# Splitting three pieces of MLP weights before, rather than after, the read of an output product, in a four-layer kernel

## The chip, the cores and the metric

The kernel runs on one core of one Trainium2 chip. The metric is the device time of one launch in microseconds; a run of the kernel before is given as the median of three. All times in the profile are microseconds from the start of the profiled span unless marked ns.

## What is computed

The input is 32 sequences of 32 tokens of width 256. Four layers follow one another. Layers 0, 2 and 3 are adapters whose weights are picked per sequence by a role; layer 1 is attention followed by two gelu MLPs, and it is the one that matters here:

```
attn_out  = softmax(x Wq (x Wk)^T * scale) (x Wv) Wp + bp
cms_out   = gelu(attn_out @ cW1 + cb1) @ cW2 + cb2 + one_hot(target_codes)
modifier  = gelu(concat(attn_out, cms_out) @ mW1 + mb1) @ mW2 + mb2
x         = clip(x + cms_out + modifier, 0, 1)
```

cW1 is 256x1024, cW2 1024x256, mW1 512x1024 and mW2 1024x256, all float32.

## The kernel before

**Two halves, four phases.** The 1024 tokens are handled as two halves of 512 columns. An MLP has a hidden part of 8 tiles (128 rows of the 1024) and an output part. Phase 0 is the first MLP (cW1, cW2) on half 0, phase 1 the same on half 1, phases 2 and 3 are the second MLP (mW1, mW2) on halves 0 and 1. In the step names `("hidden", phase, j)` is tile j and `("outer", phase, part)` the output product; below, "tile 1.2" is `("hidden", 1, 2)`. In phases 0 and 1 TensorE issues 48 matmuls of 512 columns for the eight hidden tiles (6 each) and 48 for the output product.

**Split precision.** Each float32 operand is kept as a high part and a low part, and `split_matmul` (L638, its three matmuls are L640, L641 and L642) adds high x high, high x low and low x high. So each weight is split by VectorE once it has come from memory, and each gelu tile is made twice by ScalarE (`g_full` at L1034, `g_h` at L1037) and then split by VectorE (`g_l` at L1412, which subtracts `g_h` from `g_full`).

**Weights.** They come in ten pieces of 512 KB: 0 and 1 are cW1, 2 and 3 cW2, 4 to 7 mW1, 8 and 9 mW2. A piece is loaded by SyncE's DMA queue (L551) into one of three `stage` buffers, piece p into buffer (p + 2) mod 3, and `weights(p)` on VectorE (L1246) splits it with a cast (L1257, the high part) and a subtraction (L1258, the low part). A buffer is refilled when its piece is split: the queue waits for `w_ready`, which counts split pieces.

```
                elif p > 2:
                    sp.wait_ge(w_ready, p - STAGE + 1)
                sp.dma_start(view(slot), src).then_inc(stage_in[slot], 16)
```

Pieces 4 to 7 are first read by TensorE in phase 2 (`pe.wait_ge(w_ready, 8)` in `hidden`).

**Order.** Every engine walks the same hand-written list, `plan()`, and executes those steps that concern it, in that order. No step is reordered at run time. So the place of `("weights", p)` in the list sets only where VectorE does the split, and through `w_ready` when SyncE's queue may load a later piece.

**The gelu ring.** Hidden tiles of phases 0 to 2 go through three PSUM banks (bank 2 + j mod 3). TensorE may overwrite a bank once ScalarE has made `g_h` from it (semaphore `g_high`), so tile 1.5 waits for tile 1.2's `g_h` and tile 1.7 for tile 1.4's. `g_full` has two buffers, so ScalarE's tile n waits until VectorE has made `g_l` of tile n - 2:

```
                if n >= 2:
                    act.wait_ge(g_ready, n - 1)
                act.activation(g_full[n % 2][:, 0:width], bank[b][:, 0:width], ACT.Gelu, bias=bias)
```

**Around the output product.** `("outer", 0, 0)` on VectorE waits for TensorE's sums of phase 0 and reads them into `cms_full` (L1427, two halves m = 0 and 1), then makes `cms_l` (L1433) from `cms_full` and `cms_h`. ScalarE makes `cms_h` (L1046) between the two, ahead of its gelu tiles of phase 1, and GpSimd adds `cms_full` into `x1T` (L1551). TensorE doesn't wait for any of this before its hidden tiles of phase 1, which use other banks; it needs `cms_h` and `cms_l` in phase 2 only.

Of the kernel before, what the change touches and what calls it, by code (L numbers as in the profile page):

```python
# [115 lines left out]
def plan():  # L116

    return [
        ("warm", 10), ("fold_transpose", 0), ("fold_transpose", 1), ("warm", 3), ("order",), ("pick_vecs",),
        ("fold_transpose", 2), ("spread",), ("fold", 0, 0), ("first_hot",), ("fold", 0, 1), ("fold_low", 0),  # L120
        ("fold", 1, 0), ("chunk_vecs",), ("vectors",), ("sort_rest",), ("load", 0, 0), ("fold", 1, 1),
        ("load", 0, 1), ("fold_low", 1), ("down", 0, 0), ("down", 0, 1), ("load", 0, 2), ("sort_codes",),
        ("up", 0, 0), ("up", 0, 1), ("center", 0, 0), ("load", 0, 3), ("rest",), ("down", 0, 2), ("load", 0, 6),
        ("down", 0, 3), ("center", 0, 1), ("up", 0, 2), ("late_biases",), ("turn", 0, 0), ("center", 0, 2),
        ("up", 0, 3), ("load", 0, 7), ("seq_vecs",), ("turn", 0, 1), ("weights", 0, 0), ("center", 0, 3),
        ("load", 0, 4), ("down", 0, 6), ("down", 0, 7), ("turn", 0, 2), ("up", 0, 6), ("up", 0, 7), ("turn", 0, 3),
        ("center", 0, 6), ("split", 0, 0), ("load", 0, 5), ("down", 0, 4), ("center", 0, 7), ("token_tables",),
        ("turn", 0, 6), ("down", 0, 5), ("project", 0, 0), ("weights", 0, 1), ("turn", 0, 7), ("up", 0, 4),
        ("project", 0, 1), ("split", 1, 0), ("center", 0, 4), ("up", 0, 5), ("turn", 0, 4),
        ("center", 0, 5), ("scores", 0), ("values", 0, 0), ("probs", 0), ("values", 0, 1), ("turn", 0, 5),  # L130
        ("split", 1, 1), ("codes",), ("weights", 1), ("mix", 0), ("weights", 2), ("project", 1, 0), ("project", 1, 1),
        ("values", 1, 0), ("scores", 1), ("probs", 1), ("values", 1, 1), ("hidden", 0, 0), ("hidden", 0, 1),
        ("hidden", 0, 2), ("hidden", 0, 3), ("hidden", 0, 4), ("weights", 3), ("mix", 1), ("hidden", 0, 5),
        ("hidden", 0, 6), ("hidden", 0, 7), ("weights", 4), ("outer", 0, 0), ("weights", 5), ("hidden", 1, 0),
        ("hidden", 1, 1), ("weights", 6), ("hidden", 1, 2), ("hidden", 1, 3), ("hidden", 1, 4), ("weights", 7),
        ("hidden", 1, 5), ("hidden", 1, 6), ("hidden", 1, 7), ("outer", 1, 0), ("weights", 8), ("hidden", 2, 0),
        ("hidden", 2, 1), ("hidden", 2, 2), ("hidden", 2, 3), ("weights", 9), ("hidden", 2, 4), ("hidden", 2, 5),
        ("hidden", 2, 6), ("hidden", 2, 7), ("outer", 2, 0), ("load", 2, 0), ("load", 2, 1), ("hidden", 3, 0),
        ("down", 2, 0), ("down", 2, 1), ("hidden", 3, 1), ("load", 2, 2), ("up", 2, 0), ("center", 2, 0),
        ("hidden", 3, 2), ("hidden", 3, 3), ("up", 2, 1), ("turn", 2, 0), ("center", 2, 1), ("hidden", 3, 4),  # L140
        ("load", 2, 3), ("down", 3, 0), ("down", 2, 2), ("turn", 2, 1), ("hidden", 3, 5), ("down", 2, 3),
        ("down", 3, 1), ("outer", 3, 0), ("hidden", 3, 6), ("up", 2, 2), ("center", 2, 2), ("up", 2, 3),
        ("hidden", 3, 7), ("outer", 3, 1), ("up", 3, 0), ("close", 3, 0), ("turn", 2, 2), ("outer", 3, 2),
        ("up", 3, 1), ("outer", 3, 3), ("down", 3, 2), ("center", 2, 3), ("outer", 3, 4), ("load", 2, 4),
        ("close", 3, 1), ("finish", 3, 0), ("load", 2, 5), ("down", 2, 4), ("up", 3, 2), ("outer", 3, 5),
        ("up", 2, 4), ("center", 2, 4), ("finish", 3, 1), ("turn", 2, 3), ("close", 3, 2), ("finish", 3, 2),
        ("outer", 3, 6), ("down", 2, 5), ("outer", 3, 7), ("down", 3, 3), ("load", 2, 6), ("load", 2, 7),
        ("turn", 2, 4), ("up", 2, 5), ("up", 3, 3), ("center", 2, 5), ("down", 2, 6), ("down", 2, 7),
        ("close", 3, 3), ("up", 2, 6), ("turn", 2, 5), ("up", 2, 7), ("finish", 3, 3), ("down", 3, 4),
        ("center", 2, 6), ("center", 2, 7), ("down", 3, 5), ("up", 3, 4), ("turn", 2, 6), ("close", 3, 4),  # L150
        ("finish", 3, 4), ("turn", 2, 7), ("up", 3, 5), ("down", 3, 6), ("close", 3, 5), ("down", 3, 7),
        ("finish", 3, 5), ("up", 3, 6), ("close", 3, 6), ("up", 3, 7), ("finish", 3, 6), ("close", 3, 7),
        ("finish", 3, 7),
    ]


def build(nc, a, out):

    steps = plan()
    with ExitStack() as ctx:  # L160
        at = [(nc.sbuf_base + 31) // 32 * 32]
# [1415 lines left out]
```

## Time and profile before

| what | us |
|---|---|
| median of three runs | 195.59 |
| lowest and highest | 195.21, 195.64 |
| the profiled execution's own time | 195.45 |
| its span in the profile | 193.7 |
| TensorE busy in the span | 184.1 |
| VectorE, ScalarE, GpSimd busy | 114.3, 80.8, 42.1 |

The profiled execution's time is 1.75 us more than its span. A matmul's busy time is its pipelined duration, and consecutive matmuls overlap, so TensorE's pace is read from the distance between starts rather than from durations. In the timelines a row gives the start, the duration, the engine, the line, and what is written and read; a bracket holds the idle time before the instruction and what ended it. A window's row gives TensorE, weight loads, VectorE, ScalarE and GpSimd busy time, then the granted TensorE clock, the busy share of the DMA engines and GB/s.

### The profile page before, as it was taken

What the parts mean: (1) busy time and instruction counts of PE and PEld (TensorE: products, weight loads), DVE (VectorE), ACT (ScalarE), POOL (GpSimd) and SP (SyncE); (2) the same over time, 40 slices, a digit from 0 to 9 for tenths busy, and PEclk for the clock granted to TensorE, in tenths of its full rate; (3) what the DMA queues carried; (4) which work ended last, traced back from release to release, by engine and by line L of the source; (5) the groups of instructions that cost most, each with busy time, mean ns of one, the idle gap of its engine ahead of it and who ended that gap; (6) DMA issues with size and microseconds to landing.
All of it is one profiled execution on the core that took longest, in us unless ns stands there. A gap on an engine that the chain in (4) does not pass through costs nothing.

```text
span 193.7 us, 3157 instructions
## 1 busy us (share of the span) xinstructions
PE 184.1 (95%) x1031; PEld 157.8 (81%) x1031; DVE 114.3 (59%) x283; ACT 80.8 (42%) x164; POOL 42.1 (22%) x72
## 2 busy tenths in 40 slices
PE   7979999999999999999999999999999999999980
PEld 7858787979888888778888888888888989999860
DVE  2986998799658608982193522041432136558983
ACT  0733764643798206672045544003445333222340
POOL 8474667100000006000140000000100013226431
PEclk9999999999999999999999999999999999999996
DMA  3778589993301130330000060000100003442122
GB/s 103 235 215 277 162 272 270 279 307 125 108 0 46 68 108 0 108 112 0 0 0 3 0 193 24 0 0 5 54 0 0 3 0 108 123 127 69 41 61 77
DMA packets 18874, 17.83 MB, mean 92 GB/s; under 512 B 2145, under 2 KB 17322, under 8 KB 18858
## 3 DMA queue, kind: packets, MB, share of 16 engines
q1 hardware_dynamic: 17008, 14.79, 24.8%
q0 software_dynamic: 928, 2.11, 4.1%
q10 hardware_dynamic: 922, 0.73, 1.2%
q8 instruction: 8, 0.13, 0.3%
q14 instruction: 8, 0.07, 0.1%
HBM read 16.58 MB, written 1.05 MB: 91 GB/s over the span
## 4 chain that ended last, share of the span: by engine, by line
PE 78%; DVE 11%; DMA 5%; issue 2%; ACT 1%; POOL 1%; ACTq 0%; DVEq 0%
PE bank L640 20%; PE bank L641 19%; PE bank L642 19%; PE bank L752 5%; PE bank L768 5%; DMA stage<-in_L_cond_Wq 2%; PE bank L745 2%; DMA x_tok<-in_x,from_row_i 2%; PE bank L821 2%; PE bank L808 2%; PE bank L778 1%; DVE yA L1331 1%; PE bank L747 1%; DVE yB L1350 1%; DVE cms_l L1433 1%
## 5 line engine op out<-in xcount | busy, mean ns | idle before, releaser
L1412 DVE TENSOR_TENSOR g_l<-g_full,g_h 128x512 fp32r<-128x512 f32 x32 | 21.8, 691 | 36.1 <-ACT g_h L1037 36.0
L1034 ACT ACTIVATE g_full<-bank,vecs 128x512 f32<-128x512 f32 x32 | 22.1, 691 | 43.4 <-PE bank L642 40.4
L1524 POOL TENSOR_TENSOR mvA<-mvA,power 128x1 f32<-128x1 f32 x16 | 9.4, 588 | 70.6 <-DVE mvA L1267 70.6
L1037 ACT ACTIVATE g_h<-bank,vecs 128x512 fp32r<-128x512 f32 x32 | 22.0, 687 | 0.0
L1551 POOL TENSOR_TENSOR x1T<-x1T,cms_full 128x512 f32<-128x512 f32 x4 | 6.0, 1498 | 57.2 <-DVE cms_full L1427 57.2
L640 PE MATMUL bank<-g_h,mw_h 128*128 128x256 f32 (+1 forms) x48 | 16.0, 334 | 0.0
L642 PE MATMUL bank<-g_h,mw_l 128*128 128x256 f32 (+1 forms) x48 | 15.3, 318 | 0.0
L641 PE MATMUL bank<-g_l,mw_h 128*128 128x256 f32 (+1 forms) x48 | 15.3, 318 | 0.0
L640 PE MATMUL bank<-ao_h,mw_h 128*128 128x512 f32 x32 | 13.2, 411 | 0.0
L640 PE MATMUL bank<-ao_h,cw_h 128*128 128x512 f32 x32 | 12.8, 400 | 0.1
L642 PE MATMUL bank<-ao_h,mw_l 128*128 128x512 f32 x32 | 12.5, 391 | 0.0
L641 PE MATMUL bank<-ao_l,mw_h 128*128 128x512 f32 x32 | 12.5, 391 | 0.0
L642 PE MATMUL bank<-cms_h,mw_l 128*128 128x512 f32 x32 | 12.5, 390 | 0.0
L642 PE MATMUL bank<-ao_h,cw_l 128*128 128x512 f32 x32 | 12.5, 390 | 0.0
L640 PE MATMUL bank<-cms_h,mw_h 128*128 128x512 f32 x32 | 12.5, 390 | 0.0
L641 PE MATMUL bank<-ao_l,cw_h 128*128 128x512 f32 x32 | 12.5, 390 | 0.0
L640 PE MATMUL bank<-g_h,cw_h 128*128 128x512 f32 x32 | 12.5, 390 | 0.0
L642 PE MATMUL bank<-g_h,cw_l 128*128 128x512 f32 x32 | 12.5, 390 | 0.0
L641 PE MATMUL bank<-cms_l,mw_h 128*128 128x512 f32 x32 | 12.5, 389 | 0.0
L641 PE MATMUL bank<-g_l,cw_h 128*128 128x512 f32 x32 | 12.5, 389 | 0.0
L1331 DVE TENSOR_SCALAR yA<-bank,mvA 128x256 f32<-128x256 f32 x16 | 8.6, 541 | 3.1 <-POOL mvA L1524 3.0
L1427 DVE TENSOR_TENSOR cms_full<-bank,target 128x512 f32<-128x512 f32 x4 | 2.8, 692 | 12.9 <-PE bank L642 12.9
(265 smaller groups left out, 441.5 us busy)
## 6 DMA issues: line engine op xcount, KB each, us to landing
stage<-in_L_cond_mW SPq DMA_DIRECT2D x6, 512.0 KB, 3.3
stage<-in_L_cond_cW SPq DMA_DIRECT2D x4, 512.0 KB, 5.8
wdA<-in_L_cond_W_down SPq DMA_DIRECT2D x14, 128.0 KB, 3.8
wuA<-in_L_cond_W_up SPq DMA_DIRECT2D x14, 128.0 KB, 3.8
wdB<-in_L_cond_W_down SPq DMA_DIRECT2D x12, 128.0 KB, 3.3
wuB<-in_L_cond_W_up SPq DMA_DIRECT2D x12, 128.0 KB, 3.2
wd_last<-in_L_cond_W_down SPq DMA_DIRECT2D x4, 128.0 KB, 2.3
wu_last<-in_L_cond_W_up SPq DMA_DIRECT2D x4, 128.0 KB, 2.3
```

The costliest lines, as they stand in the source:

```text
L640: pe.matmul(dst, w[0], x[0], start=first, stop=False)
L641: pe.matmul(dst, w[0], x[1], start=False, stop=False)
L642: return pe.matmul(dst, w[1], x[0], start=False, stop=last)
L745: pe.matmul(bank[b][:, m * P:(m + 1) * P], x[:, m, :], ident[:, :], start=(m == 0), stop=False, is_transpose=True, skip_group_check=True)
L752: mm = pe.matmul(bank[b][:, D + part * P:D + (part + 1) * P], wd[:, k, :], x[:, k, :], start=False, stop=(k == KD - 1), skip_group_check=True)
L768: mm = pe.matmul(dst, h[:, part, :], wu[:, :], start=False, stop=(part == len(turns) - 1), skip_group_check=True)
L1034: act.activation(g_full[n % 2][:, 0:width], bank[b][:, 0:width], ACT.Gelu, bias=bias)
L1037: act.activation(g[0][:, j, 0:width], bank[b][:, 0:width], ACT.Gelu, bias=bias).then_inc(g_high, 1)
L1331: dve.tensor_scalar(yA[k][:, :], bank[chain_bank(layer, c)][:, 0:D], mvA[:, k, 0:1], mvA[:, k, 2:3], ALU.subtract, ALU.mult).then_inc(norm ...
L1412: dve.tensor_tensor(g[1][:, j, 0:width], g_full[n % 2][:, 0:width], g[0][:, j, 0:width].bitcast(F32), ALU.subtract).then_inc(g_ready, 1)
L1524: pool.tensor_tensor(mv[:, k, 2:3], mv[:, k, 1:2], power[:, :], ALU.pow).then_inc(done, 1)
L1551: pool.tensor_tensor(half, half, cms_full[:, m, :], ALU.add).then_inc(sum_ready, 1)
```

## The change

In `plan()` the steps `("weights", 5)`, `("weights", 6)` and `("weights", 7)` move. Before, piece 5 came right after `("outer", 0, 0)` and ahead of tile 1.0, piece 6 after tile 1.1 and piece 7 after tile 1.4. Now all three stand right after `("weights", 4)` and in front of `("outer", 0, 0)`. Only VectorE executes `weights` steps; the other engines' own orders are the same as before. SyncE's queue has the same order too, but its waits for `w_ready` refer to the splits that moved.

```
-        ("hidden", 0, 6), ("hidden", 0, 7), ("weights", 4), ("outer", 0, 0), ("weights", 5), ("hidden", 1, 0),
-        ("hidden", 1, 1), ("weights", 6), ("hidden", 1, 2), ("hidden", 1, 3), ("hidden", 1, 4), ("weights", 7),
+        ("hidden", 0, 6), ("hidden", 0, 7), ("weights", 4), ("weights", 5), ("weights", 6), ("weights", 7), ("outer", 0, 0), ("hidden", 1, 0),
+        ("hidden", 1, 1), ("hidden", 1, 2), ("hidden", 1, 3), ("hidden", 1, 4),
         ("hidden", 1, 5), ("hidden", 1, 6), ("hidden", 1, 7), ("outer", 1, 0), ("weights", 8), ("hidden", 2, 0),
```

## Rows read from the trace of the kernel before

**Rows 1.** The page: the span, and busy time by engine.

```profile
span 193.7 us, 3157 instructions
...
PE 184.1 (95%) x1031; PEld 157.8 (81%) x1031; DVE 114.3 (59%) x283; ACT 80.8 (42%) x164; POOL 42.1 (22%) x72
```

**Rows 2.** Waits of TensorE's weight loads, 59 to 95, then 95 to the end.

```profile
PEld bank L640 <- ACT g_h L1037: 1.0, 2, 0.5
...
PEld bank L768 <- ACT hB L947: 0.4, 1, 0.4
```

**Rows 3.** Timeline of TensorE, single matmuls.

```profile
62.95 0.39 PE L640 MATMUL bank<-g_h,cw_h 128*128 128x512 f32 x1
...
73.83 0.39 PE L640 MATMUL bank<-ao_h,cw_h 128*128 128x512 f32 x1
...
80.41 0.39 PE L642 MATMUL bank<-ao_h,cw_l 128*128 128x512 f32 x1
80.91 0.50 PE L640 MATMUL bank<-ao_h,cw_h 128*128 128x512 f32 x1
...
83.56 0.39 PE L642 MATMUL bank<-ao_h,cw_l 128*128 128x512 f32 x1
83.98 0.50 PE L640 MATMUL bank<-ao_h,cw_h 128*128 128x512 f32 x1
...
85.47 0.40 PE L640 MATMUL bank<-g_h,cw_h 128*128 128x512 f32 x1
```

**Rows 4.** Timeline of ScalarE, gelu tiles of phase 1.

```profile
76.75 0.69 ACT L1034 ACTIVATE g_full<-bank,vecs 128x512 f32<-128x512 f32 x1
77.34 0.68 ACT L1037 ACTIVATE g_h<-bank,vecs 128x512 fp32r<-128x512 f32 x1
79.59 0.69 ACT L1034 ACTIVATE g_full<-bank,vecs 128x512 f32<-128x512 f32 x1 [1.57 <-DVE g_l L1412]
...
82.66 0.69 ACT L1034 ACTIVATE g_full<-bank,vecs 128x512 f32<-128x512 f32 x1 [0.65 <-PE bank L642]
```

**Rows 5.** Timeline of VectorE, from the split of piece 4 on.

```profile
65.89 1.23 DVE L1258 TENSOR_TENSOR mw_l<-stage,mw_h 128x1024 fp32r<-128x1024 f32 x1
72.67 0.69 DVE L1427 TENSOR_TENSOR cms_full<-bank,target 128x512 f32<-128x512 f32 x1 [5.56 <-PE bank L642]
74.03 0.69 DVE L1427 TENSOR_TENSOR cms_full<-bank,target 128x512 f32<-128x512 f32 x1 [0.67 <-PE bank L642]
74.64 2.39 DVE L1433 TENSOR_TENSOR cms_l<-cms_full,cms_h 128x512 fp32r<-128x512 f32 x2
76.95 0.68 DVE L1257 CAST mw_h<-stage 128x1024 fp32r<-128x1024 f32 x1
...
78.81 1.29 DVE L1412 TENSOR_TENSOR g_l<-g_full,g_h 128x512 fp32r<-128x512 f32 x2
80.01 0.69 DVE L1257 CAST mw_h<-stage 128x1024 fp32r<-128x1024 f32 x1
...
81.88 1.29 DVE L1412 TENSOR_TENSOR g_l<-g_full,g_h 128x512 fp32r<-128x512 f32 x2
```

**Rows 6.** Issue of piece 7; landing of piece 7, mW1, all stage loads; one 0.25 us window.

```profile
67.14 0.33 SPq L551 DMA_DIRECT2D stage<-in_L_cond_mW  x1
...
DMA to landing us min/median/max: 3.1/3.1/3.1
...
DMA to landing us min/median/max: 3.1/3.3/3.3
...
DMA to landing us min/median/max: 3.0/3.5/8.4
...
70.00:70.25 0.25, 0.25 (x3) 0.21 (x2) 0.00 (x0) 0.00 (x0) 0.00 (x0) 1.00 0.00 0
```

**Rows 7.** Timeline: GpSimd's second addition, and the second `cms_l` beside it.

```profile
74.80 1.68 POOL L1551 TENSOR_TENSOR x1T<-x1T,cms_full 128x512 f32<-128x512 f32 x1
...
75.41 1.62 DVE L1433 TENSOR_TENSOR cms_l<-cms_full,cms_h 128x512 fp32r<-128x512 f32 x1
```

## The prediction

> **What bounds the kernel now.** I read the page's busy times first: TensorE is busy for 184.1 of 193.7 us, and VectorE only for 114.3 [rows 1]. So VectorE's work matters only where TensorE ends up waiting for it. The waits of TensorE come next. In the stretch of the change, from 59 to 95, its weight loads waited twice, 1.0 us in all, both times for ScalarE's `g_h` [rows 2]. From 95 to the end the longest wait of the same view is 0.4 us, in the tail, and nothing in between is of that size [rows 2]. So from the end of phase 1 on TensorE runs without a hole until the last adapter windows: a microsecond gained in phase 1 should move everything behind it.
>
> The timelines then say who makes `g_h` late. TensorE starts tile 1.0 at 73.83, stops after 80.41, goes on with tile 1.5 at 80.91, and stops a second time between 83.56 and tile 1.7 at 83.98 [rows 3]. By the bank ring these two wait for `g_h` of tiles 1.2 and 1.4.
>
> - ScalarE ended tile 1.1 at 77.34 + 0.68 = 78.02 and then stood for 1.57 us, waiting for VectorE's `g_l`, before it began tile 1.2 at 79.59 [rows 4]. What it waited for is `g_l` of tile 1.0, whose input was ready by 76.7 (tile 1.1's gelu follows at 76.75). VectorE was splitting piece 5, from 76.95 to 78.81 [rows 5].
> - Tile 1.4 began at 82.66 after 0.65 us of idling [rows 4]. The row names TensorE, but TensorE had issued that tile's last matmul at 80.41 [rows 3] and had long finished it. The other thing that this line waits for is `g_l` of tile 1.2, which VectorE began at 81.88, behind the split of piece 6 from 80.01 on [rows 5], and ended at about 82.57.
>
> Meanwhile VectorE had nothing to do from the end of piece 4's split, 65.89 + 1.23 = 67.12, to 72.67; the row shows 5.56 us of idling [rows 5], in which TensorE ran phase 0's output product. That hole is where the change puts its work.
>
> **The change part by part.**
>
> *Taken away from phase 1: three splits.* A split occupies VectorE from 76.95 to 78.81, 1.86 us [rows 5]; the next, of piece 6, occupies it from 80.01 to 81.88, 1.87 us. Without piece 5's split `g_l` of tile 1.0 starts right after `cms_l`, at 76.95, and is done by about 77.64 (0.69, the duration of a lone 128x512 VectorE operation [rows 5]). ScalarE then isn't held by it. TensorE issues tile 1.2's last matmul at 73.83 + 17 x 0.2266 = 77.68, and with its 0.39 us ScalarE can begin tile 1.2 at about 78.1 and end it 1.27 us later, the time from 76.75 to 78.02 that a tile takes [rows 4], at 79.4. TensorE wants that bank at 80.64, so 1.2 us of slack replace a wait. From there ScalarE needs 1.27 us per tile where TensorE takes 6 x 0.2266 = 1.36, so the slack doesn't shrink. Tile 1.4's wait goes by the same sum. Piece 7's split cost TensorE nothing: it fell in the time when the output product of phase 1 was already running.
>
> *What the two waits cost.* The straightforward comparison is 48 matmuls against 48 matmuls of the same shape. Phase 0's output product takes from 62.95 to 73.83, 10.88 us, or 0.2266 each. Phase 1's eight hidden tiles take from 73.83 to 85.47, 11.64 us [rows 3]. The excess is **0.76 us**, and that is the term I use. It is bounded from below by the two holes alone: (80.91 - 80.41 - 0.23) + (83.98 - 83.56 - 0.23) = 0.46 us; the rest is slower spacing right after a restart, which would have to stay for another reason. From above it is bounded by the 1.0 us that the waits view gives, which counts some normal spacing with it.
>
> *Added in front of the output product's read: the same three splits.* Three splits back to back are 3 x 1.86 = 5.58 us. From the moment when VectorE could go on after piece 4's split, 5.56 us before 72.67, they end at 72.69. The first read of the product begins 0.02 us late, and the second, at 74.03, isn't touched, because it waits for TensorE. I take the cost as zero. Its bounds: nothing below; above, the 5.56 us hole could be missed by some tenths if semaphore turnarounds add up. That still costs nothing, since the first read may slip by 74.03 - 0.69 - 72.67 = 0.67 us before it delays the second, and TensorE has another 1.2 us of slack in the gelu ring behind it. Together VectorE may be 1.9 us late before TensorE loses anything.
>
> *Loads.* Pieces 5 and 6 are in early enough: the later of the two loads needs piece 3's split, which stands in the list in front of tile 0.5 and so four steps before piece 4's. Piece 7's load needs piece 4's split; it was issued at 67.14 and landed 3.1 us later, at 70.3 [rows 6]. It will be issued at the same time. VectorE comes to it after two splits, at 67.11 + 3.72 = 70.8. The margin is 0.5 us. SyncE's queue then issues piece 8 when piece 5 is split, at about 69.0, and piece 9 at about 70.9, instead of at 78.9 and 82.0. Traffic of piece 7 has ended by 70.0 (a busy share of 0.00 in the quarter of a microsecond after it [rows 6]), and piece 8's begins about 0.9 us after its issue, so they don't meet. Nothing else stands in that queue until piece 9 is split in phase 2, so moving them costs nothing.
>
> For this wait the Trainium skill speaks against the change. In "DMA: Bandwidth & Descriptors", section "Rules for kernel authors", it says to issue a DMA early and wait for it late, so that its fixed cost hides behind compute; the change waits for piece 7 half a microsecond after it lands and not some 14 us after. By the page's fit for another kind of queue (2.0 us fixed, then 436 GB/s) the estimate for 512 KB is 3.2 us, which the row's 3.1 bears out; by its note that memory access may take 2 us under high load it could be 5 us, landing at 72.3. Even then the first read comes at 74.2, and the sum stays what it is, by the slack above.
>
> *GpSimd beside `cms_l`.* The second `cms_l` took 1.62 us beside GpSimd's second addition, against 0.69 for a lone operation of its size [rows 5, 7]. The change moves neither by more than hundredths, but the order in which they start may flip. If GpSimd's second addition came ahead of both `cms_l`, both would follow it at 74.80 + 1.68 = 76.48 and end at about 77.9 instead of 77.03. `g_l` of tile 1.0 would be ready at 78.6, and ScalarE's tile 1.2 would start 0.5 us late; that stays inside the 1.2 us.
>
> The skill's page "SBUF — State Buffer" tells of such a lock: a VectorE instruction with two SBUF inputs and a GpSimd instruction that reads SBUF exclude each other, and the one that starts first holds the ports to its end. The rows agree with it, and by it the sum is still 0.76.
>
> **The sum.** The profiled execution took 195.45 us, of which 193.7 are span. Less 0.76 it becomes 194.69 (span 192.9). Its own time is 0.14 below the median of 195.59, so for the median I predict 195.59 - 0.76 = **194.83 us**, 0.39% faster. With the term's bounds: 194.6 to 195.1.
>
> **The rivals.**
>
> - *Only part of the wait goes.* Some other delay keeps one of the two holes open, say tile 1.7's: the gain is then 0.27 to 0.4 us and the time 195.2 to 195.3. For it: ScalarE has little to spare once it is late (1.27 against 1.36 us per tile). Against: the slack of 1.2 us just worked out.
> - *The gain is not passed on.* TensorE reaches phase 2 0.76 us earlier and is given it back later, because something there doesn't move with it. The time stays at 195.6. For it: about 100 us of other stages lie behind, and TensorE, VectorE and GpSimd alternate in the tail. Against: no wait of note in that stretch [rows 2], and I find no load or split there whose start doesn't itself hang on TensorE.
> - *Slower: piece 7 lands late.* The 14 loads into the stage buffers took 3.0 to 8.4 us, median 3.5 [rows 6]. VectorE now stands in front of the read of the product until piece 7 is in. Landing at 70.8 costs nothing, later than about 72.7 TensorE pays for each microsecond, and the whole is slower than before when it lands after 73.5 (6.3 us after issue), and by over 0.2% after 73.9. At 8.4 us it lands at 75.5; TensorE loses 2.8 us, and the time is 194.83 + 2.8 = 197.6. Against: the slow ones shared the queue with other loads, the four loads of mW1 landed within 3.1 to 3.3 [rows 6], and nothing shares the queue at 67.
>
> **How the numbers follow.** No difference of less than 0.2% (0.39 us) can be told from no change here. My forecast has 0.77; the part gain 0.09; no gain 0.09; slower 0.05. Of the forecast's 0.77 a small part, 0.04, falls under 0.39 us of gain by the lower bound and by the scatter between runs (0.43 us from lowest to highest); of the part gain nearly all does, and of "not passed on" all. So faster 0.75, within 0.2% 0.20, slower 0.05. The range: the forecast's own with scatter is 194.4 to 195.2; with the part gain in it, 194.4 to 195.4.
>
> **What would show it.** In the profile of the changed kernel: splits of pieces 4 to 7 back to back from 65.2 to about 72.7; the idle time before the first `cms_full` near zero rather than 5.56; no wait of TensorE's weight loads for `g_h` in phase 1; 48 matmuls from tile 1.0 to the start of the output product in 10.9 us rather than 11.64; span 192.9. It would be wrong if TensorE showed a new wait in phase 1 (then the stage load or the read of the product is the place to look), or if the start of phase 2 came 0.76 us earlier and the end did not.

## The result, and the profile after

| | before | after |
|---|---|---|
| median of 12 runs | 195.56 us | 194.75 us |
| lowest and highest | 194.92, 196.16 | 194.28, 195.07 |
| ratio, with its 95% interval | | 0.9953 (0.9934 to 0.9971) |
| span of the profiled execution | 193.7 us | 192.5 us |

The changed kernel is faster by 0.47% (0.29% to 0.66%), which is 0.92 us of 195.56, or 0.57 to 1.29; the two medians lie 0.81 us apart. Predicted were 0.76 us and 194.83.

The waits of TensorE's weight loads come first, from 59 to 95 and then from 95 to the end. In the first stretch the view of the changed kernel lists nothing at all, where the kernel before had 1.0 us for `g_h` [rows 2]; what is left of the second is the same as before:

```profile
PEld bank L768 <- ACT hB L947: 0.4, 1, 0.4
PEld bank L745 <- issue: 0.2, 1, 0.2
```

The timeline of TensorE, after; the first matmul of phase 0's output product, of tile 1.0, of phase 1's output product and of phase 2:

```profile
62.56 0.39 PE L640 MATMUL bank<-g_h,cw_h 128*128 128x512 f32 x1
...
73.44 0.39 PE L640 MATMUL bank<-ao_h,cw_h 128*128 128x512 f32 x1
...
84.32 0.39 PE L640 MATMUL bank<-g_h,cw_h 128*128 128x512 f32 x1
...
95.20 0.39 PE L640 MATMUL bank<-ao_h,mw_h 128*128 128x512 f32 x1
```

The three distances are each 10.88 us for 48 matmuls. The middle one, the hidden tiles of phase 1, was 11.64 us before [rows 3]. That is the change's whole effect: 0.76 us. The profiled spans differ by 1.2 us, because this execution was already 0.39 us ahead when it came to phase 0's output product (62.56 against 62.95), long before any instruction that moved. From there to the end the two traces take 193.7 - 62.95 = 130.75 and 192.5 - 62.56 = 129.94 us, 0.81 us less (spans are given to a tenth only).

The timeline of VectorE, after. To set a row beside one of before, add the 0.39 us:

```profile
65.50 1.23 DVE L1258 TENSOR_TENSOR mw_l<-stage,mw_h 128x1024 fp32r<-128x1024 f32 x1
66.65 0.68 DVE L1257 CAST mw_h<-stage 128x1024 fp32r<-128x1024 f32 x1
...
70.37 0.69 DVE L1257 CAST mw_h<-stage 128x1024 fp32r<-128x1024 f32 x1
71.09 1.23 DVE L1258 TENSOR_TENSOR mw_l<-stage,mw_h 128x1024 fp32r<-128x1024 f32 x1
72.28 0.69 DVE L1427 TENSOR_TENSOR cms_full<-bank,target 128x512 f32<-128x512 f32 x1
73.64 0.69 DVE L1427 TENSOR_TENSOR cms_full<-bank,target 128x512 f32<-128x512 f32 x1 [0.67 <-PE bank L642]
74.25 2.39 DVE L1433 TENSOR_TENSOR cms_l<-cms_full,cms_h 128x512 fp32r<-128x512 f32 x2
76.56 0.68 DVE L1412 TENSOR_TENSOR g_l<-g_full,g_h 128x512 fp32r<-128x512 f32 x1
```

Pieces 4 to 7 stand back to back, and the 5.56 us of idling in front of the first `cms_full` [rows 5] are gone. That read begins 1.16 us before tile 1.0's first matmul (73.44 - 72.28), as it did before (73.83 - 72.67): it isn't late by anything one can see. The `g_l` of tile 1.0 now follows `cms_l` directly.

ScalarE, after: its tiles 1.1 and 1.2. The 1.57 us of waiting in front of tile 1.2 [rows 4] are gone, the tiles follow TensorE every 1.36 us, and tile 1.2 is done at 78.31 + 0.68 = 78.99, 1.25 us before TensorE wants its bank at 80.24:

```profile
76.36 0.69 ACT L1034 ACTIVATE g_full<-bank,vecs 128x512 f32<-128x512 f32 x1
76.95 0.68 ACT L1037 ACTIVATE g_h<-bank,vecs 128x512 fp32r<-128x512 f32 x1
77.72 0.69 ACT L1034 ACTIVATE g_full<-bank,vecs 128x512 f32<-128x512 f32 x1
78.31 0.68 ACT L1037 ACTIVATE g_h<-bank,vecs 128x512 fp32r<-128x512 f32 x1
```

In the changed kernel the load of piece 7 was issued at 66.8 and landed 3.2 us later, at 70.0; its cast began at 70.37 without a wait on it.

### The profile page after: what moved, and what is told of

Same layout as the page of the kernel before. It is cut to its first block, busy times and chain, and to the rows that moved or that the text cites. A ratio compares the mean times of both kernels' runs of the same rounds, so it can differ in the third digit from the quotient of the medians.

```text
span 192.5 us, 3157 instructions
## 1 busy us (share of the span) xinstructions
PE 183.5 (95%) x1031; PEld 158.0 (82%) x1031; DVE 114.7 (60%) x283; ACT 81.1 (42%) x164; POOL 42.1 (22%) x72
## 4 chain that ended last, share of the span: by engine, by line
PE 82%; DVE 8%; DMA 4%; issue 2%; POOL 1%; ACT 0%; ACTq 0%; DVEq 0%
PE bank L640 21%; PE bank L641 20%; PE bank L642 20%; PE bank L752 5%; PE bank L768 5%; DMA stage<-in_L_cond_Wq 2%; PE bank L745 2%; PE bank L821 2%; DMA x_tok<-in_x,from_row_i 2%; PE bank L808 2%; PE bank L778 1%; DVE yA L1331 1%; PE bank L747 1%; DVE yB L1350 1%; DVE yB L1357 1%
## 5 line engine op out<-in xcount | busy, mean ns | idle before, releaser
L1046 ACT CAST cms_h<-cms_full 128x512 fp32r<-128x512 f32 x4 | 2.5, 622 | 19.3 <-PE bank L642 9.6
```

## How the experiments are compared

The ratios carry an interval of 0.2 to 0.4% to each side, which is as much as the change itself, so the traces decide. The time in which a kernel reaches phase 0's output product differs from execution to execution by up to 2.7 us for reasons that come before any edit. Therefore the table gives, beside the ratio, the 48 hidden matmuls of phase 1 (start of tile 1.0 to start of phase 1's output product) and the rest of the span from phase 0's output product on. All times are in us; a span is given to a tenth, so the last column is good to about 0.1. In the edits below, the lines of `plan()` are shortened to the steps around those that moved, and those of only5, late6 and alllate are shown against the kernel before.

| kernel | ratio to before (95%) | 48 hidden matmuls | phase 0's output product to the end |
|---|---|---|---|
| before | | 85.47 - 73.83 = 11.64 | 193.7 - 62.95 = 130.75 |
| the change | 0.9953 (0.9934 to 0.9971) | 84.32 - 73.44 = 10.88 | 192.5 - 62.56 = 129.94 |
| repeat: the change again | 0.9982 (0.9957 to 1.0006) | 84.74 - 73.86 = 10.88 | 192.9 - 62.98 = 129.92 |
| only5 | 0.9972 (0.9951 to 0.9993) | 85.79 - 74.91 = 10.88 | 194.0 - 64.03 = 129.97 |
| late6 | 0.9977 (0.9960 to 0.9993) | 84.90 - 73.58 = 11.32 | 193.1 - 62.70 = 130.40 |
| alllate | 0.9967 (0.9950 to 0.9985) | 87.00 - 76.12 = 10.88 | 195.2 - 65.24 = 129.96 |
| load7_late1 | 0.9976 (0.9952 to 1.0001) | 84.56 - 73.67 = 10.89 | 192.7 - 62.79 = 129.91 |
| load7_late2 | 1.0063 (1.0036 to 1.0089) | 88.02 - 75.42 = 12.60 | 196.2 - 64.54 = 131.66 |
| early89 | 0.9979 (0.9955 to 1.0002) | 84.42 - 73.55 = 10.87 | 192.6 - 62.66 = 129.94 |
| before_pool | 1.0061 (1.0035 to 1.0086) | 87.30 - 74.52 = 12.78 | 195.5 - 63.64 = 131.86 |
| late2_pool | 1.0076 (1.0039 to 1.0113) | 87.04 - 73.86 = 13.18 | 195.2 - 62.98 = 132.22 |
| before_quiet | 0.9963 (0.9945 to 0.9982) | 84.37 - 73.49 = 10.88 | 192.5 - 62.61 = 129.89 |
| late2_quiet | 1.0049 (1.0029 to 1.0069) | 86.40 - 73.99 = 12.41 | 194.6 - 63.11 = 131.49 |

In every row the last column goes up or down with the one before it, within 0.1 us: what TensorE loses in phase 1 is never won back, and what it wins is never given back.

The second measurement of the change gave 0.9982 with an interval that reaches 1.0006; the two intervals overlap, and 0.76 us is 0.39%, inside both. By its total time alone that second measurement would not tell the change from no change; its 48 matmuls do.

## Experiments: which split, and where it goes

**only5.** Piece 5 alone is moved.

```
-  ("weights", 4), ("outer", 0, 0), ("weights", 5), ("hidden", 1, 0),
+  ("weights", 4), ("weights", 5), ("outer", 0, 0), ("hidden", 1, 0),
```

> Only piece 5 moves in front of the read of half 0's output product; pieces 6 and 7 stay after tiles 1.1 and 1.4, as before. Theory A (piece 5's split makes the gelu tiles late, and once it is gone the 1.2 us of slack swallow piece 6's split): both holes of TensorE are gone, the 48 hidden matmuls of phase 1 take 10.9 us instead of 11.64, and the time is 0.76 us below before, about 194.8. In the trace the g_l of tile 1.2 comes some 0.4 us later than ScalarE wants it, and TensorE doesn't notice. Theory B (each hole belongs to its own piece, tile 1.5's to piece 5 and tile 1.7's to piece 6): one hole stays, the 48 matmuls take about 11.2 us, the time is 0.4 us below before, about 195.2.

The 48 matmuls took 10.88 us. Theory A holds against theory B: moving one split of 1.86 us is worth the whole gain. The timeline of ScalarE in this kernel shows piece 6's split still making the `g_l` of tile 1.2 late, so that tile 1.4 starts after 0.57 us of waiting; TensorE never notices:

```profile
80.55 0.69 ACT L1034 ACTIVATE g_full<-bank,vecs 128x512 f32<-128x512 f32 x1
...
82.38 0.69 ACT L1034 ACTIVATE g_full<-bank,vecs 128x512 f32<-128x512 f32 x1 [0.57 <-DVE g_l L1412]
```

**late6.** Piece 5 stays, pieces 6 and 7 go behind tile 1.7.

```
   ("outer", 0, 0), ("weights", 5), ("hidden", 1, 0), ("hidden", 1, 1),
-  ("weights", 6), ("hidden", 1, 2), ("hidden", 1, 3), ("hidden", 1, 4), ("weights", 7), ("hidden", 1, 5),
-  ("hidden", 1, 6), ("hidden", 1, 7), ("outer", 1, 0)
+  ("hidden", 1, 2), ("hidden", 1, 3), ("hidden", 1, 4), ("hidden", 1, 5), ("hidden", 1, 6), ("hidden", 1, 7),
+  ("weights", 6), ("weights", 7), ("outer", 1, 0)
```

> Piece 5 stays behind the read of half 0's output product, as before; pieces 6 and 7 are split after the g_l of tile 1.7 instead of among the tiles. Theory A and B agree on what is seen first: tile 1.5's hole of 0.27 to 0.38 us stays. By both, tile 1.7's hole should go, since piece 6 no longer delays the g_l of tile 1.2; the 48 matmuls take about 11.3 us, the time is 0.3 to 0.4 us below before, about 195.2. Theory C (both holes come from piece 5 alone, the second by ScalarE never catching up at 1.27 us per tile against 1.36): both holes stay and the time is that of before.

11.32 us: 0.44 above the clean 10.88, one wait in the stretch, and it is tile 1.5's. Theory C is out. The waits of TensorE's weight loads from 55 to 95, and the matmul behind the wait:

```profile
PEld bank L640 <- ACT g_h L1037: 0.5, 1, 0.5
```

```profile
80.65 0.50 PE L640 MATMUL bank<-ao_h,cw_h 128*128 128x512 f32 x1
```

Tile 1.5 was due at 73.58 + 30 x 0.2266 = 80.38 and began at 80.65, 0.27 us late; the other 0.17 us are slower spacing of the matmuls behind the wait. Taken with only5: piece 6 made a hole only where piece 5's split had already made the tiles late.

The timeline of ScalarE also shows how it catches up. Its tiles 1.2, 1.3 and 1.4 begin 1.16 and 1.14 us apart, while TensorE takes 1.36 us per tile:

```profile
79.33 0.69 ACT L1034 ACTIVATE g_full<-bank,vecs 128x512 f32<-128x512 f32 x1 [1.57 <-DVE g_l L1412]
...
80.49 0.69 ACT L1034 ACTIVATE g_full<-bank,vecs 128x512 f32<-128x512 f32 x1
...
81.63 0.70 ACT L1034 ACTIVATE g_full<-bank,vecs 128x512 f32<-128x512 f32 x1
```

**alllate.** All three go behind tile 1.7.

```
-  ("outer", 0, 0), ("weights", 5), ("hidden", 1, 0), ("hidden", 1, 1), ("weights", 6), ("hidden", 1, 2),
+  ("outer", 0, 0), ("hidden", 1, 0), ("hidden", 1, 1), ("hidden", 1, 2),
...
+  ("hidden", 1, 7), ("weights", 5), ("weights", 6), ("weights", 7), ("outer", 1, 0),
```

> Pieces 5, 6 and 7 are all split after the g_l of tile 1.7, in front of the read of half 1's output product. If what matters is only that they are gone from among the gelu tiles, this gains as much as the change: no hole, 48 matmuls in 10.9 us, 0.76 us below before, about 194.8. The three splits then run from 86.5 to 92.1 or so, in VectorE's idle time before its next read at 94.1. If filling the idle time in front of half 0's read has a worth of its own (earlier loads of pieces 8 and 9), the time is above that of the change.

10.88 us, as the change. Where the splits went to doesn't matter, only that piece 5 left. The splits ran from 89.1 to 94.8 in this trace and VectorE still waited 2.01 us for TensorE in front of its next read.

**repeat.** The changed kernel as it is, beside those three.

> The changed kernel once more, on the same chip as the other three, as the mark to compare them with: 0.76 us below before by the 48 matmuls, 0.8 to 0.9 by its first measurement.

10.88 us again, and 129.92 from phase 0's output product on.

**early89.** The changed kernel with the two remaining pieces moved as well, out of phase 2.

```
-  ("outer", 1, 0), ("weights", 8), ("hidden", 2, 0), ..., ("weights", 9), ("hidden", 2, 4)
+  ("weights", 8), ("weights", 9), ("outer", 1, 0), ("hidden", 2, 0), ..., ("hidden", 2, 4)
```

> The changed kernel, but pieces 8 and 9 too are split in front of a read of an output product, half 1's, in VectorE's 7.6 us of idle time there, instead of among phase 2's tiles. If the change gained because TensorE was waiting, this gains nothing, since no wait of TensorE is left from 59 to the tail: within 0.2% of the change, about 194.8. If it gained because VectorE's idle time was filled, this gains again, some tenths of a microsecond.

129.94 us from phase 0's output product on, the same as the change. Filling VectorE's idle time is worth nothing in itself.

## Experiments: how much lateness the new place bears

**load7_late1.** The changed kernel; the load of piece 7 waits for one more split.

```
-  sp.wait_ge(w_ready, p - STAGE + 1)
+  sp.wait_ge(w_ready, 6 if p == 7 else p - STAGE + 1)
```

> The changed kernel, but SyncE's queue issues the load of piece 7 only when piece 5 is split (about 68.6 in the changed kernel's trace, not 66.8). It lands 3.2 us later, at 71.8, and VectorE's split of it ends at 73.7, so the first read of the output product is 1.4 us late, the second 0.7 us, and ScalarE's first tile of phase 1 0.7 us. By the slack of 1.25 us in the gelu ring TensorE loses nothing: the time is that of the change, about 194.8. If there were no slack, or half of it, TensorE would show a wait of 0.1 to 0.7 us in phase 1.

10.89 us: nothing lost, as expected, but by a hair. The timeline of VectorE:

```profile
72.16 0.69 DVE L1257 CAST mw_h<-stage 128x1024 fp32r<-128x1024 f32 x1 [1.48 <-DMA stage<-in_L_cond_mW]
...
74.03 1.28 DVE L1427 TENSOR_TENSOR cms_full<-bank,target 128x512 f32<-128x512 f32 x2
75.40 2.94 DVE L1433 TENSOR_TENSOR cms_l<-cms_full,cms_h 128x512 fp32r<-128x512 f32 x2
78.27 1.28 DVE L1412 TENSOR_TENSOR g_l<-g_full,g_h 128x512 fp32r<-128x512 f32 x2
```

The first read comes at 74.03; on time would be 1.16 before tile 1.0, at 73.67 - 1.16 = 72.51. It is 1.52 us late. ScalarE then began tile 1.2 at 79.04 and ended it at about 80.3, and TensorE wanted that bank at 73.67 + 30 x 0.2266 = 80.47; its weight loads already show a wait of 0.2 us. A matmul begins some 0.05 us after the `g_h` it waits for has ended (80.85 and 80.91 in the kernel before), so 0.12 us were left. By the prediction it should have been 0.4 us. What it had not counted stands in the third row: the `cms_l` pair took 2.94 us beside GpSimd's addition. It is 1.29 us in late2_quiet below, where the addition is out of the way.

**load7_late2.** The same, one split further.

```
+  sp.wait_ge(w_ready, 7 if p == 7 else p - STAGE + 1)
```

> The changed kernel, but the load of piece 7 is issued only when piece 6 is split (about 70.5). It lands at 73.7, its split ends at 75.6, the first read is 3.3 us late, the second at 76.2 instead of 73.64, ScalarE's first tile of phase 1 2.6 us late. By the slack of 1.25 us TensorE waits 1.3 us for the g_h of tile 1.0 in front of tile 1.3: the time is 1.3 to 1.4 us above that of the change, about 196.1, and 0.5 us above before. If a late read of the product costs nothing (the rival that VectorE's lateness is always hidden here), the time is 194.8.

The kernel is slower than before, by 0.63% (0.36% to 0.89%), and so the slower rival of the prediction is real once the load is late enough. But TensorE lost 12.60 - 10.88 = 1.72 us and not 1.3. The first read was at 77.49, 3.23 us late (on time: 75.42 - 1.16). There are two waits and not one, in front of tile 1.3 and tile 1.5:

```profile
PEld bank L640 <- ACT g_h L1037: 2.0, 2, 1.4
```

```profile
80.65 0.50 PE L640 MATMUL bank<-ao_h,cw_h 128*128 128x512 f32 x1 [0.99 <-ACT g_h L1037]
...
83.81 0.50 PE L640 MATMUL bank<-ao_h,cw_h 128*128 128x512 f32 x1
```

The first lies 80.65 - (75.42 + 18 x 0.2266) = 1.15 us behind time, about as computed. The second was not foreseen: tile 1.5 was due at 75.42 + 30 x 0.2266 = 82.22 and came 1.59 us behind time, 0.44 us more than tile 1.3. It follows a `cms_l` pair of 2.93 us. This made GpSimd's addition a suspect, also for the kernel before, where the pair took 2.39 us.

## Experiments: GpSimd's addition

**before_pool.** The kernel before, its splits where they were; the addition waits for both `cms_l`.

```
   if phase < 2:
+      pool.wait_ge(cms_ready, KD * (phase + 1))
       for m in range(KD):
```

> The kernel before, with one edit: GpSimd adds cms_full into x1T only after VectorE has made both cms_l of that half. In the kernel before the pair of cms_l takes 2.39 us beside that addition; alone it would take 0.69 each, and end at about 76.1 instead of 77.03. Piece 5's split, left where it is, would then run from 76.0 to 77.9, the g_l of tile 1.0 end at 78.5 instead of 79.5, and ScalarE end the g_h of tile 1.2 at about 79.9, in front of TensorE's wish for that bank at 80.64. Theory D (the holes need both piece 5's split and GpSimd's collision with cms_l): no hole, 48 hidden matmuls in 10.9 us, 0.76 us below before, about 194.8, though no split is moved. Theory A alone (piece 5's split is enough, the collision is nothing): both holes stay, 11.64 us, and the time is that of before.

Neither theory's number: 12.78 us, with the kernel 0.61% slower than before. The timelines of VectorE and of GpSimd say why:

```profile
75.33 1.46 DVE L1433 TENSOR_TENSOR cms_l<-cms_full,cms_h 128x512 fp32r<-128x512 f32 x2
76.71 0.69 DVE L1257 CAST mw_h<-stage 128x1024 fp32r<-128x1024 f32 x1
77.43 2.19 DVE L1258 TENSOR_TENSOR mw_l<-stage,mw_h 128x1024 fp32r<-128x1024 f32 x1
79.55 2.37 DVE L1412 TENSOR_TENSOR g_l<-g_full,g_h 128x512 fp32r<-128x512 f32 x2
```

```profile
76.87 3.90 POOL L1552 TENSOR_TENSOR x1T<-x1T,cms_full 128x512 f32<-128x512 f32 x2 [40.32 <-DVE cms_l L1433]
```

`cms_l` became as short as expected (1.46 us for the pair). The collision had only moved on: the low part of piece 5 took 2.19 us instead of 1.23, two `g_l` took 2.37 instead of 1.29, and the addition itself 3.90 us instead of 3.04. VectorE lost 2.0 us on them where it had lost 0.9 on `cms_l`. The profile gives GpSimd's spans only roughly; the reading rests on VectorE's. The run doesn't decide between the theories as they were put, but it shows that this collision is paid for in TensorE's time.

**late2_pool.** load7_late2 with the same edit.

> The changed kernel with piece 7's load issued only after piece 6's split, and in addition GpSimd's addition held back until both cms_l are made. Without the second edit TensorE lost 1.72 us in phase 1: 1.15 in front of tile 1.3, by ScalarE's late start, and the rest in front of tile 1.5, where the g_h of tile 1.2 was late after a cms_l pair of 2.93 us. If the collision with GpSimd makes the second hole, it goes and the loss is 1.15 to 1.3 us (48 matmuls in 12.0 to 12.2 us); if the second hole comes from ScalarE or from VectorE's lateness itself, the loss stays at 1.7 us.

13.18 us: worse here too. The load came later as well (VectorE waited 3.76 us for it), and the first read was at 76.51, 3.81 us late. There are three waits, 2.7 us in all. Tile 1.3 came 79.66 - (73.86 + 18 x 0.2266) = 1.72 us behind time:

```profile
79.66 0.50 PE L640 MATMUL bank<-ao_h,cw_h 128*128 128x512 f32 x1 [1.56 <-ACT g_h L1037]
```

The `cms_l` pair took 1.29 us, but the addition now met the `g_l`, three of which took 3.73 us. As to the second hole the run is inconclusive, for the same reason as before_pool.

**before_quiet.** The kernel before; GpSimd adds half 0 only when VectorE is through with tile 1.7 and idle.

```
   if phase < 2:
+      if phase == 0:
+          pool.wait_ge(g_ready, 2 * JT)
       for m in range(KD):
```

> The kernel before, with GpSimd's addition of half 0 held back until VectorE has made the g_l of tile 1.7, that is into VectorE's idle time during phase 1's output product. In the run before this one, where it was held back only until cms_l, it met piece 5's split and two g_l and the holes grew from 0.76 to 1.9 us. Now nothing meets it. Theory D (the holes need both piece 5's split and a collision of VectorE with GpSimd): cms_l takes 1.4 us for the pair, piece 5's split ends at about 77.9, the g_l of tile 1.0 at 78.5, the g_h of tile 1.2 at 79.9 and that of tile 1.4 at 83.0, both in front of TensorE's wish (80.64 and 83.35): no hole, 48 hidden matmuls in 10.9 us, about 0.76 us below before with all splits where they were. Theory A alone (the split is enough): at least tile 1.5's hole stays and the time is within 0.4 us of before.

10.88 us, ratio 0.9963 (0.9945 to 0.9982), 129.89 us from phase 0's output product on. The kernel before with every split among the gelu tiles, as it was, has no hole once nothing collides with VectorE there. The timelines of VectorE and GpSimd:

```profile
74.30 1.46 DVE L1433 TENSOR_TENSOR cms_l<-cms_full,cms_h 128x512 fp32r<-128x512 f32 x2
75.68 0.69 DVE L1257 CAST mw_h<-stage 128x1024 fp32r<-128x1024 f32 x1
76.41 1.23 DVE L1258 TENSOR_TENSOR mw_l<-stage,mw_h 128x1024 fp32r<-128x1024 f32 x1
77.55 1.29 DVE L1412 TENSOR_TENSOR g_l<-g_full,g_h 128x512 fp32r<-128x512 f32 x2
```

```profile
88.03 2.54 POOL L1553 TENSOR_TENSOR x1T<-x1T,cms_full 128x512 f32<-128x512 f32 x2 [52.49 <-DVE g_l L1412]
```

The `g_l` of tile 1.0 begins 77.55 - 73.49 = 4.06 us after tile 1.0's first matmul, where it was 78.81 - 73.83 = 4.98 [rows 3, 5]. That 0.92 us is the difference between a hole and none. Theory D holds, and theory A by itself is out: piece 5's split stands where it stood, and there is no hole.

**late2_quiet.** load7_late2 with that edit.

> The changed kernel with piece 7's load issued only after piece 6's split, and GpSimd's addition of half 0 held back until the g_l of tile 1.7. The first hole, in front of tile 1.3, stays: 1.15 us if the first read of the product is 3.2 us late, 1.7 if it is 3.8 us late, as in the two runs so far. The second hole, in front of tile 1.5, goes if the collision with GpSimd made it: 48 matmuls in 12.1 to 12.7 us by the load's landing. If VectorE's lateness alone made it, both stay and they take 0.4 us more than that.

12.41 us, one wait (1.6 us, in front of tile 1.3) and no second hole, although the first read, at 76.30, was 3.47 us late and in load7_late2 only 3.23. The second hole of load7_late2 was the collision's doing. Tile 1.3 was due at 73.99 + 18 x 0.2266 = 78.07 and came 1.38 us behind time:

```profile
79.45 0.50 PE L640 MATMUL bank<-ao_h,cw_h 128*128 128x512 f32 x1 [1.22 <-ACT g_h L1037]
```

Lateness of the read less lateness of tile 1.3 is the slack in front of that tile: 3.47 - 1.38 = 2.09 us here, 3.81 - 1.72 = 2.09 in late2_pool and 3.23 - 1.15 = 2.08 in load7_late2.

## Why the prediction was right, point by point

- **TensorE's two waits are the price, 0.76 us.** Right, and shown three ways: 10.88 us in the changed kernel, in only5 and in alllate. The slow spacing after a restart went with the holes, so that neither the bound of 0.46 nor that of 1.0 us applied.
- **The gain passes to the end.** Right: 130.75 against 129.94 from phase 0's output product on, and the last column of the table follows the one before it in all kernels. The rivals "only part" and "not passed on" did not occur. What "only part" would have been worth stands in late6, which leaves one hole open: a gain of 11.64 - 11.32 = 0.32 us, inside the 0.27 to 0.4 of the rival.
- **The splits fit into the hole.** Right to some hundredths: predicted to end at 72.69, they ended at 72.32, which is 72.71 with the 0.39 us added.
- **Piece 7 lands in time.** Right: at 70.0 for a cast at 70.37, so 0.4 us of margin where 0.5 was predicted. The rival of a late load was real in mechanism (load7_late2, 0.63% slower than before) and didn't occur.
- **Each hole has its own piece.** The prediction traced tile 1.5's hole to piece 5 and tile 1.7's to piece 6. The rows are as it said, but as causes they are not two. Without piece 5's split the slack swallows piece 6's (only5).
- **ScalarE has little to spare once it is late.** Wrong, in the rival "only part" and in the sum on the slack. The 1.27 us are the time that one tile takes from start to end, but two tiles overlap: late6 shows 1.15 us from tile to tile. Against TensorE's 1.36 us a late ScalarE gains 0.2 us per tile and not 0.09. This speaks for the forecast.
- **GpSimd's collision is harmless.** Right for the changed kernel, where it moved by hundredths and cost nothing. But it was weighed only there. In the kernel before it is half of the cause: the holes need piece 5's split *and* the collision, and taking away either closes them (only5, before_quiet). The prediction laid them to the splits alone. Its number could still come out right, because the 0.76 us were measured as the excess of 48 matmuls over 48 others, whatever caused it, and because the change takes away one of the two causes.
- **VectorE may be 1.9 us late.** Too much by 0.3. With the collision the changed kernel bears about 1.6 us: load7_late1 was 1.52 late, lost 0.01 and had 0.12 left, and tile 1.5 in load7_late2 gives 3.23 - 1.59 = 1.64. Without the collision tile 1.3's bank is the first to be late, at 2.1 us (late2_quiet). The difference is GpSimd's addition lengthening `cms_l`. The landing time from which TensorE pays would thus have been about 72.4 and not 72.7. This also means that the late landing at 72.3, which the prediction called harmless, would have been harmless by some 0.15 us only: its first read at 74.2 is 1.5 us late, as in load7_late1.

The Trainium skill, in "SBUF — State Buffer", section "SBUF: two separate sides", says that a VectorE instruction with two SBUF inputs and a GpSimd instruction that reads SBUF shut each other out for a whole instruction; the one that starts first goes through. The runs agree: `cms_l`, `mw_l` and `g_l`, which all have two inputs in SBUF, were stretched by 0.9 to 1.6 us (a pair of `cms_l` from 1.3 or 1.5 to 2.4 and 2.9) when they met the addition, and the addition took 2.54 us by itself against 3.04 and 3.90. In before_pool they take turns: the first addition begins during piece 5's cast and ends at 78.54, `mw_l` ends at 79.62, the second addition at 80.77 and the first `g_l` at 81.32, each about one instruction's time after the other. The advice of the Trainium skill in "DMA: Bandwidth & Descriptors", section "Rules for kernel authors", to wait for a load late was a fair warning: the distance from on time to a loss was about 1.6 us here.

No run pointed to a version that beats the change: it leaves no wait of TensorE from 59 us to the last adapter windows, and before_quiet, only5, alllate and early89 are its equals, within 0.1 us from phase 0's output product on.

## What to carry to other kernels

Start from the waits of the engine that bounds the kernel, and follow them back to what was *late* on the way there: here a split of 1.9 us in the wrong place, beside a collision, cost 0.76 us, while filling 5.6 us of idle time was worth nothing by itself (alllate leaves it empty and is as fast). When a VectorE instruction takes twice its usual time in a timeline, look for what GpSimd does in that stretch; holding GpSimd's work back by one step may push it into something worse (before_pool, 0.6% slower than before), so place it where VectorE idles (before_quiet, 0.4% faster). And compare traces from the last common point before the edit, not from the start of the span.

## What the runs showed of the hardware that was not expected

- **A collision costs both sides, and its place sets the price.** By themselves the two additions took 2.54 us and the `cms_l` pair 1.46. Beside each other they took 3.04 and 2.39; put against `mw_l` and `g_l`, the additions took 3.90 and VectorE lost 2.0 us.
- **The first 60 us scatter, everything behind them does not.** Phase 0's output product began between 62.56 and 65.24 us in these traces; the time from there to the end repeats to 0.1 us for kernels with the same hidden stage (129.89 to 129.97 over seven traces). Part of the scatter is the gathered load of `x` (L1495), which the chain of waits gives 3.69 us in the changed kernel's trace and 4.16 in that of before. Another part is TensorE at the start: the six matmuls of L648 took 0.67 us in both of these, and 1.28 us in alllate's trace. These are rows of that chain:

```profile
10.15 3.69 DMA x_tok<-in_x,from_row_i
```

```profile
10.05 4.16 DMA x_tok<-in_x,from_row_i
```

```profile
8.64 1.28 PE bank L648 x6
```

A third part is TensorE's granted clock, in load7_late2's trace alone. It was 0.50 there from 15 to 17 us, the lower level of 1.2 GHz, after TensorE had been busy for 0.34 us of the microsecond from 13 to 14; in before's trace it had been busy for 0.85 us of that one and kept 1.00. Four matmuls of L752 took 0.85 us in place of 0.45. The load of `x` landed at 14.21 in both traces, and phase 0's output product began at 64.54 in the one and at 62.95 in the other. The windows from 14 to 18, load7_late2 first, then before:

```profile
14.00:18.00 4.00, 3.65 (x18) 3.62 (x19) 1.59 (x9) 0.82 (x3) 1.55 (x2) 0.57 1.06 335
```

```profile
14.00:18.00 4.00, 3.65 (x25) 2.88 (x26) 2.69 (x13) 1.86 (x6) 1.95 (x3) 1.00 1.00 303
```

What makes the load of `x` slower, and the matmuls of L648 in alllate's trace at a granted clock of 1.00, is left open: no run here was made for it.
